# Four layers of graph network on one core: the rows that SP and ACT fetch beside POOL, in one column of every fourth group instead of every second

## The chip, the cores and the metric

The kernel runs on one core of a Trainium2 chip. The metric is the device time of the whole program in microseconds. The profile is of one execution of it.

## The reference, cut to what matters

Four graph layers run one after the other over 12500 nodes and 200000 edges that are sorted by destination. Two of them are attention layers, one sums edge attributes, and the last one has a matrix for each of eight edge types. What the change touches is always the same step: for every edge a row of a table is taken by an index, and the rows of the edges of one destination are summed.

```python
# layer b (attention, 4 heads): a row of h for every edge, weighted, summed by destination
h = (x @ W).reshape(n, H, C)
alpha = a_src[src_a] + a_dst[dst_a] + a_edge
...
out = jax.ops.segment_sum(alpha[:, :, None] * h[src_a], dst_a, num_segments=n)
# last layer: a row of x @ W_rel[type] for every edge, summed by destination
h = jnp.einsum('nd,rdo->rno', x, W_rel)
msg = h[edge_type, src]
agg = jax.ops.segment_sum(msg, dst, num_segments=n)
```

## The kernel before

The program is a row of stages: a graph stage, edges and nodes of layer a, edges and nodes of layer b (the nodes stage also computes the third layer), edges of the relation layer ("rel"), and its nodes. Each engine has its own program for a stage; semaphores set the order between engines, and there is no scheduler: the order on an engine is the order in which the code is written.

**An edges stage.** The edges are laid out as 128 partitions times 1568 columns. 16 columns make a group (GC), so there are 98 groups (NG). `rows` (edge_rows in the trace) has NS slots, six in layer b and in rel, and a group lives in one of them, slot g % NS. For each group, in this order:

1. POOL fills the slot: one indirect DMA per column, which takes 128 table rows by 128 indices. Before it starts on group g it waits until group g - NS, which was in the slot before, is stored, and until group g - NS + 1 is summed (`summed` counts finished groups).
2. DVE turns the rows into running sums along the strands of edges (in layer b also weights, with exponentials by ACT), and signals `summed`.
3. SP stores the whole slot to DRAM (`sums_b`, `sums_rel`), which frees the slot for POOL once it has landed.

**Helped groups.** In layer b and in rel, POOL leaves out the last column of some groups, those in `helped_b`: groups 7, 9, 11, ..., 95, which are 45 of 98. The 128 rows of that column are fetched by SP and ACT, 64 each. This is `Helped.fetch`: it waits for the slot as POOL does, loads up to 32 indices into registers (one TENSOR_LOAD), and then issues one small DMA per row; in the program that is a register operation, a move and the DMA, all on the queue of the issuing engine. Three semaphores (`fetched`, by turns) count rows that have landed, and DVE waits in `Helped.wait` for all 128 of them before it starts on a helped group.

The calls stand in the loops of the engines, behind what the engine does for group g. SP stores group g and then fetches for groups g + 4 and g + 3, 32 rows each; only one of the two is a helped group, so SP fetches 32 rows in every pass. ACT has its exponential and the copy of edge terms in layer b (L1223, L1225), in rel a copy of `keep` (L2144), and then fetches for g + 3 and g + 2 (b) or g + 2 and g + 1 (rel), also 32 rows in every pass. Both engines work in order, so SP's next store stands behind its 32 rows, and ACT's next exponential behind its own.

Lines of the profile: L247 is the register load, L249 and L250 are a row's issue, L1158 and L2113 POOL's indirect DMAs in b and in rel, L1194 and L2128 the stores, L1316 DVE's first instruction on a group in b, L2197 the addition in rel that waits for the rows.

Of the kernel before, what the change touches and what calls it, by code (L numbers as in the profile page):

```python
# [15 lines left out]
P = 128  # L16
# [39 lines left out]
class Steps(Signal):  # L56


    n = 0
# [6 lines left out]
def build(nc, io, n_nodes, n_edges):  # L66
# [59 lines left out]
    def turns(n, depth, slot):  # L126

        return (n - slot + depth - 1) // depth
# [39 lines left out]
    regs_sync, regs_scalar = [], []  # L168
# [31 lines left out]
    def group_columns(ap, g):  # L200

        return ap.rearrange("p (k c) -> p c k", c=NC)[:, g * GS:(g + 1) * GS, :]

    def group_columns_of_heads(ap, g):
        return ap.rearrange("p (k c) h -> p c k h", c=NC)[:, g * GS:(g + 1) * GS, :, :]
# [7 lines left out]
    def every(n, first):  # L213

        return {g: h for h, g in enumerate(range(first, NG - 1, n))}
# [3 lines left out]
        at = [natural(g, LAST) for g in place]  # L219
        return ap[:, at[0]:at[-1] + 1:at[1] - at[0]]  # L220

    helped_b = every(2, 7)

    class Helped:

# [12 lines left out]
        def fetch(self, e, regs, g, p0, n):  # L238

            if g not in self.place:  # L240
                return
            h, s = self.place[g], g % self.NS
            e.wait_ge(*self.stored[s].at(16 * (g // self.NS)))
            e.wait_ge(*self.summed.at(g - self.NS + 2))
            for p in range(p0, p0 + n, len(regs)):
                m = min(len(regs), p0 + n - p)
                e.load(regs[0:m], self.index[h:h + 1, p:p + m])  # L247
                for i in range(m):
                    row = e.snap(regs[i])  # L249
                    e.dma_start(self.rows[p + i:p + i + 1, s, LAST, 0:self.W], self.table[bass.ds(row, 1), :]  # L250
                                ).then_inc(self.fetched[h % 3].sem, 16)

        def wait(self, e, g):
            if g in self.place:
                h = self.place[g]
                e.wait_ge(*self.fetched[h % 3].at(16 * P * (h // 3 + 1)))

    def sum_rows(sums, g):
        return sums[g * GS * NV:(g + 1) * GS * NV, :].rearrange("(t p k) w -> p t (k w)", p=P, k=GK)

    def border_rows(sums):
        return sums[EP:EP + NV, :].rearrange("(p k) w -> p k w", k=GK)
# [831 lines left out]
    def attention_edges(L, sb, dst_l, edge_logit, first, attr=None, feat_dram=None, proj=None):  # L1094
# [13 lines left out]
        helped = Helped(L.name, helped_b if L.AE else {}, helped_src, L.table, L.W, rows, NS, stored, summed)  # L1108
        gathered = [sem_of(f"edges_gathered{i}", helped.all_by_pool(i)) for i in range(NS)]

        def parts(g):

            return [(0, GS)] if g < NG - 1 else [(t, t + 1) for t in range(GS)]
# [54 lines left out]
        def sync(e):  # L1168
            def load(g):
                if attr is not None:  # L1170
                    if g >= NS:
                        e.wait_ge(*stored[g % NS].at(16 * (g // NS)))
                        e.wait_ge(*attr_summed.at(g - NS + 2))
                    e.dma_start(attrs[:, g % NS, :, :], attr[:, g, :, :]).then_inc(attr_loaded[g % NS].sem, 16)
                if feat_dram is not None:
                    if g >= 2:
                        e.wait_ge(*feats_used.at(g - 1))
                    e.dma_start(feats[:, g % 2, :, :], feat_dram[:, g, :, :]).then_inc(feats_loaded[g % 2].sem, 16)

            for g in range(2):  # L1180
                load(g)
            for g in range(NG):
                if g + 2 < NG:
                    load(g + 2)
                if g == NG - 1:
                    crossing.q_load(e)
                    if beside:
                        beside.q_load(e)
                e.wait_ge(*summed.at(g + 1))
                if L.AE:  # L1190
                    e.wait_ge(*terms_copied.at(g + 1))
                if attr is not None:
                    e.wait_ge(*attr_summed.at(g + 1))
                e.dma_start(sum_rows(L.sums, g), rows[:, g % NS, :, :].rearrange("p (t k) w -> p t (k w)", t=GS)  # L1194
                            ).then_inc(stored[g % NS].sem, 16)
                if L.AE:
                    helped.fetch(e, regs_sync, g + 4, 0, P // 4)
                    helped.fetch(e, regs_sync, g + 3, P // 4, P // 4)
            for s in range(NS):
                e.wait_ge(*stored[s].at(16 * turns(NG, NS, s)))  # L1200
            crossing.q_row(e)

        def scalar(e):
            for g in range(NG):
                R = rows[:, g % NS, :, :]
                at = wd[:, g % 2, :, :, :]
                if attr is not None:
                    if g >= 1:
                        e.wait_ge(*attr_summed.at(g))
                    e.activation(keep_now, group_columns(keep[:, :], g), ACT.Copy).then_inc(keep_copied.sem, 1)  # L1210
                for part, (first, end) in enumerate(parts(g)):
                    cols = slice(first * GK, end * GK)
                    e.wait_ge(*for_exp.at(g + part + 1))
                    if H == 1:
                        e.activation(at[:, 0, cols, :], at[:, 0, cols, :], ACT.Exp).then_inc(weight_exped.sem, 1)  # L1215
                        e.activation(factors[:, 1, cols, :], at[:, 1, cols, :], ACT.Exp).then_inc(exped.sem, 1)
                        if part == 0:
                            e.wait_ge(*weight_exped.at(g + 1))
                            for i in range(first * GK, end * GK):
                                done = e.activation(R[:, i, 0:NW], R[:, i, 0:NW], ACT.Copy, scale=wd[:, g % 2, 0, i, :])  # L1220
                            done.then_inc(weighted.sem, 1)
                    else:
                        e.activation(factors[:, :, cols, :], at[:, :, cols, :], ACT.Exp).then_inc(exped.sem, 1)  # L1223
                if L.AE:
                    e.activation(R[:, :, L.A0:L.W].rearrange("p (t k) h -> p t k h", t=GS),  # L1225
                                 group_columns_of_heads(edge_logit[:, :, :], g), ACT.Copy).then_inc(terms_copied.sem, 1)
                    helped.fetch(e, regs_scalar, g + 3, P // 2, P // 4)
                    helped.fetch(e, regs_scalar, g + 2, 3 * P // 4, P // 4)
            crossing.scalar(e)

        def vector(e):
# [133 lines left out]
        def tensor(e):  # L1365
# [6 lines left out]
            crossing.tensor(e)  # L1372

        return Programs(sync, scalar, gpsimd, vector, tensor)

    class NodeSums:
# [706 lines left out]
    def edges_rel_stage(local, own_part):  # L2083
# [10 lines left out]
        helped = Helped("rel", helped_b, helped_rel, table_rel, D, rows, NS, stored, summed)  # L2094
# [29 lines left out]
        def sync(e):  # L2124
            crossing.q_load(e)
            for g in range(NG):
                e.wait_ge(*summed.at(g + 1))
                e.dma_start(sum_rows(sums_rel, g), rows[:, g % NS, :, :].rearrange("p (t k) w -> p t (k w)", t=GS)  # L2128
                            ).then_inc(stored[g % NS].sem, 16)
                helped.fetch(e, regs_sync, g + 4, 0, P // 4)  # L2130
                helped.fetch(e, regs_sync, g + 3, P // 4, P // 4)
            for g in range(NG - NS, NG):
                e.wait_ge(*stored[g % NS].at(16 * (g // NS + 1)))
            e.wait_ge(*crossing.added.at(1))
            e.dma_start(border_rows(sums_rel), crossing.head).then_inc(row_stored.sem, 16)
            e.wait_ge(*row_stored.at(16))

        def scalar(e):
            e.dma_start(w_self[:, :], io["d_self_wT"]).then_inc(self_loaded.sem, 16)
            e.dma_start(b_self[:, :], io["d_self_b"].broadcast_to([P, D])).then_inc(self_loaded.sem, 16)  # L2140
            for g in range(NG):
                if g >= 2:
                    e.wait_ge(*summed.at(g - 1))
                e.activation(ps[:, 4 + g % 2, 0:GC].rearrange("p (t k) -> p t k", t=GS), group_columns(keep[:, :], g), ACT.Copy  # L2144
                             ).then_inc(keep_copied.sem, 1)
                helped.fetch(e, regs_scalar, g + 2, P // 2, P // 4)
                helped.fetch(e, regs_scalar, g + 1, 3 * P // 4, P // 4)

        def tensor(e):
            e.wait_ge(*self_loaded.at(32))  # L2150
# [11 lines left out]
        def vector(e):  # L2162
# [43 lines left out]
            crossing.v_add(e)  # L2206

        return Programs(sync, scalar, gpsimd, vector, tensor)

    def nodes_rel_stage(local, own_part):  # L2210
# [230 lines left out]
```

## Time and profile before

| what | value |
|---|---|
| time, median of 3 runs | 9703.39 us (9676.36 to 9703.77) |
| the profiled execution | 9693.45 us, span 9687.8 us |
| busy in the span | POOL 4960.1 us (51%), DVE 3381.4 (35%), ACT 1027.7 (11%), PE 649.9 (7%) |
| edges of a: first gather to last store | 321.8 to 2557.6 us |
| edges of b | 2933.2 to 6072.8 us |
| edges of rel | 6507.7 to 9535.8 us |

Busy time does not contain the issue of DMAs by SP and ACT, nor register operations; these stand under SPq and ACTq (the queues' sequencers). Some 6 us lie outside the span. The two stages that the change touches take 6168 us of it.

### The profile page before, as it was taken

The numbers are of one execution on the slowest core, as the hardware profiler recorded it, in microseconds if no ns is written. First come the engines' busy times: TensorE is split into PE (matmuls) and PEld (weight loads), VectorE is DVE, ScalarE is ACT, GpSimd is POOL, SyncE is SP. The second block draws the span as 40 slices with busy tenths as digits, with TensorE's granted clock in tenths as the row PEclk, the third lists the DMA queues.
The fourth block names the chain that finished last, engine by engine and source line by source line (L and its number), as shares of the span: only waits on it lengthen the run. The fifth ranks groups of instructions, "written<-read, shape, count | busy, mean of one in ns | idle before, by whom it ended". The sixth has DMA issues, their size and how long they took to land.

```text
span 9687.8 us, 57509 instructions
## 1 busy us (share of the span) xinstructions
PE 649.9 (7%) x2460; PEld 434.8 (4%) x2460; DVE 3381.4 (35%) x6204; ACT 1027.7 (11%) x3093; POOL 4960.1 (51%) x5237
## 2 busy tenths in 40 slices
PE   1100000000240000000000000680000000000000
PEld 1100000000140000000000000340000000000000
DVE  6555555555663322222222222761111111111113
ACT  1222222222120000000000000560000000000000
POOL 5766666666456444444444443326444444444445
PEclk6555555555565555555555555795555555555555
DMA  4455666665533222222222222452222222222222
GB/s 155 149 180 182 207 186 191 192 205 183 175 108 86 72 71 72 69 68 73 70 72 70 72 70 75 166 194 67 67 65 68 68 65 68 68 65 69 68 68 97
DMA packets 344911, 1045.34 MB, mean 108 GB/s; under 512 B 111529, under 2 KB 139564, under 8 KB 306594
## 3 DMA queue, kind: packets, MB, share of 16 engines
q1 hardware_dynamic: 157746, 670.54, 19.3%
q0 software_dynamic: 172192, 365.19, 14.9%
q10 hardware_dynamic: 14544, 5.93, 0.3%
q14 instruction: 409, 3.35, 0.1%
q8 instruction: 20, 0.33, 0.0%
HBM read 527.27 MB, written 513.96 MB: 107 GB/s over the span
## 4 chain that ended last, share of the span: by engine, by line
SPq 37%; issue 31%; DVE 14%; another core or an unknown queue 8%; PE 3%; ACT 2%; POOL 2%; ACTq 1%; DMA 1%; DVEq 0%; POOLq 0%
SPq L250 22%; SPq L249 7%; SPq L247 7%; DVE ps L1281 2%; DVE ps L1256 2%; DVE edge_rows L1286 1%; POOL node_sums L1387 1%; DVE edge_rows L1264 1%; DVE feat_prod L1343 1%; ACT edge_rows L1220 1%; DVE edge_logit L1356 1%; PE ps L2028 1%; ACT hn L1761 1%; ACTq L250 1%
## 5 line engine op out<-in xcount | busy, mean ns | idle before, releaser
L2113 POOL DMA_INDIRECT edge_rows<-table_rel,rel_row x1523 | 1436.7, 943 | 1661.2 <-DMA sums_rel<-edge_rows 1115.6
L1158 POOL DMA_INDIRECT edge_rows<-table_b,src_i x1523 | 1437.2, 944 | 1644.4 <-DMA sums_b<-edge_rows 1173.8
L1158 POOL DMA_INDIRECT edge_rows<-table_a,src_i x1568 | 1479.5, 944 | 707.2 <-issue 484.6
L2197 DVE TENSOR_TENSOR edge_rows<-edge_rows,ps 128x1024 f32<-128x1024 f32 x195 | 238.0, 1220 | 2295.4 <-DMA edge_rows<-table_rel 2215.2
L1286 DVE TENSOR_TENSOR edge_rows<-edge_rows,ps 128x1032 f32<-128x1032 f32 (+1 forms) x390 | 484.2, 1241 | 955.7 <-remote 727.0
L1350 DVE TENSOR_TENSOR edge_rows<-edge_rows,ps 128x2112 f32<-128x2112 f32 (+1 forms) x99 | 230.8, 2332 | 1000.4 <-ACT ps L1223 963.5
L1220 ACT ACTIVATE edge_rows<-edge_rows,weight_decay 128x129 f32<-128x129 f32 x1560 | 492.8, 391 | 210.3 <-issue 210.3
L1281 DVE TENSOR_TENSOR ps<-edge_rows,ps 128x1032 f32<-128x1032 f32 (+1 forms) x390 | 485.6, 1245 | 8.6 <-issue 1.9
L1316 DVE TENSOR_TENSOR z<-edge_rows,dst_logit 128x16 f32<-128x16 f32 (+2 forms) x198 | 39.9, 201 | 1194.1 <-DMA edge_rows<-table_b 1179.2
L1223 ACT ACTIVATE ps<-weight_decay 128x128 f32<-128x128 f32 (+1 forms) x99 | 27.7, 280 | 3034.7 <-DVE weight_decay L1337 1595.5
L2144 ACT ACTIVATE ps<-keep 128x16 f32<-128x16 f32 x98 | 19.6, 201 | 3001.4 <-issue 1558.3
L2182 DVE TENSOR_TENSOR ps<-edge_rows,ps 128x1024 f32<-128x1024 f32 x195 | 239.5, 1228 | 249.4 <-ACT ps L2144 197.5
L886 PE MATMUL ps<-ident,edge_rows 128*128 128x128 f32 x16 | 3.9, 426 | 4543.9 <-DVE edge_rows L2197 2313.5
L1256 DVE TENSOR_TENSOR ps<-edge_rows,ps 128x1024 f32<-128x1024 f32 x195 | 239.0, 1225 | 0.0
L1264 DVE TENSOR_TENSOR edge_rows<-edge_rows,ps 128x1024 f32<-128x1024 f32 x195 | 236.6, 1214 | 0.1
L991 PE MATMUL ps<-ident,edge_rows 128*1 128x128 f32 (+1 forms) x16 | 3.7, 413 | 3166.1 <-DVE edge_rows L1286 3166.1
L886 PEld LDWEIGHTS ps<-ident,edge_rows 128*128 128x128 f32 x16 | 3.1, 224 | 4544.6 <-DVE edge_rows L2197 2313.8
L1387 POOL DMA_INDIRECT node_sums<-sums_b,sum_row x98 | 97.2, 992 | 214.4 <-DVE out_b L1493 171.3
L2028 PE MATMUL ps<-w_rel,own_part 128*128 128x512 f32 x392 | 185.8, 611 | 10.5 <-DVE rel L1943 8.9
L1215 ACT ACTIVATE weight_decay<-weight_decay 128x16 f32<-128x16 f32 (+1 forms) x99 | 21.4, 216 | 1407.9 <-issue 740.3
L991 PEld LDWEIGHTS ps<-ident,edge_rows 128*1 128x1 f32 (+1 forms) x16 | 1.7, 116 | 3167.8 <-issue 3152.4
L1589 POOL DMA_INDIRECT dst_logit_b<-node_logit_b,start_row x98 | 99.0, 1010 | 82.1 <-DVE node_logit_b L422 53.5
(296 smaller groups left out, 3221.8 us busy)
## 6 DMA issues: line engine op xcount, KB each, us to landing
sums_a<-edge_rows SPq DMA_DIRECT2D x98, 2064.0 KB
sums_b<-edge_rows SPq DMA_DIRECT2D x98, 1120.0 KB, 4.2
edge_rows<-in_ea SPq DMA_DIRECT2D x98, 1024.0 KB
sums_rel<-edge_rows SPq DMA_DIRECT2D x98, 1024.0 KB, 3.9
table_rel<-rel SPq DMA_DIRECT2D x98, 512.0 KB
edge_rows<-table_b SPq DMA_DIRECT2D x2880, 0.5 KB
edge_rows<-table_b ACTq DMA_DIRECT2D x2880, 0.5 KB
edge_rows<-table_rel ACTq DMA_DIRECT2D x2880, 0.5 KB
```

The source lines that it names most:

```text
L247: e.load(regs[0:m], self.index[h:h + 1, p:p + m])
L249: row = e.snap(regs[i])
L250: e.dma_start(self.rows[p + i:p + i + 1, s, LAST, 0:self.W], self.table[bass.ds(row, 1), :]).then_inc(self.fetched[h % 3].sem, 16)
L1158: e.indirect_dma_start(out=rows[:, s, i, 0:L.W], out_offset=None, in_=L.table, in_offset=bass.IndirectOffsetOnAxis(ap=src[:, at:at + 1], a ...
L1220: done = e.activation(R[:, i, 0:NW], R[:, i, 0:NW], ACT.Copy, scale=wd[:, g % 2, 0, i, :])
L1256: attr_step.append(then(e.tensor_tensor(old_attr, before(g, t)[:, :, L.W:L.WS], bc(keep_now[:, t, :].unsqueeze(2), [P, GK, D]), ALU.mult)))
L1264: done = e.tensor_tensor(now, now, old_attr, ALU.add)
L1281: done = then(e.tensor_tensor(heads(old), heads(before(g, t)), bc(decay_now.unsqueeze(3), [P, GK, H, C + 1]), ALU.mult))
L1286: done = e.tensor_tensor(now, now, old, ALU.add)
L2028: done = e.matmul(ps[:, 4 + 2 * (j % 2) + h, 0:half * D], own_part[:, j, :], w_rel[:, h * half:(h + 1) * half, :].rearrange("p r d -> p (r ...
L2113: e.indirect_dma_start(out=rows[:, s, i, :], out_offset=None, in_=table_rel, in_offset=bass.IndirectOffsetOnAxis(ap=rel_row[:, at:at + 1], ...
L2182: e.tensor_tensor(old, before, keep_now, ALU.mult).then_inc(step.sem, 1)
```

## The change

`helped_b` becomes every fourth group: 7, 11, ..., 95, which are 23 groups. A new function `share` spreads the rows of a helped group over successive passes. SP takes 16 rows in each of four passes, for groups g + 5, g + 4, g + 3 and g + 2. ACT takes 16 in each of four passes in b, for g + 4 down to g + 1, and 22, 21 and 21 rows in three of four passes in rel, for g + 3 down to g + 1. Of each call only one group is a helped one, so each pass has one register load and its rows. POOL gets the 22 columns in each stage that are no longer helped.

```diff
-    helped_b = every(2, 7)
+    helped_b = every(4, 7)
...
+        def share(self, e, regs, g, p0, sizes):
+
+            for i, n in enumerate(sizes):
+                self.fetch(e, regs, g - i, p0 + sum(sizes[:i]), n)
...
                 if L.AE:
-                    helped.fetch(e, regs_sync, g + 4, 0, P // 4)
-                    helped.fetch(e, regs_sync, g + 3, P // 4, P // 4)
+                    helped.share(e, regs_sync, g + 5, 0, [P // 8] * 4)
...
-                    helped.fetch(e, regs_scalar, g + 3, P // 2, P // 4)
-                    helped.fetch(e, regs_scalar, g + 2, 3 * P // 4, P // 4)
+                    helped.share(e, regs_scalar, g + 4, P // 2, [P // 8] * 4)
...
-                helped.fetch(e, regs_sync, g + 4, 0, P // 4)
-                helped.fetch(e, regs_sync, g + 3, P // 4, P // 4)
+                helped.share(e, regs_sync, g + 5, 0, [P // 8] * 4)
...
-                helped.fetch(e, regs_scalar, g + 2, P // 2, P // 4)
-                helped.fetch(e, regs_scalar, g + 1, 3 * P // 4, P // 4)
+                helped.share(e, regs_scalar, g + 3, P // 2, [22, 21, 21])
```

POOL in layer b, groups 7 to 9 (slots 1 to 3), before. A row is an instruction or a run of equal ones; what it waits for stands in brackets; the first indirect DMA of a group waits for its slot, and the others follow it.

```order
L1158 DMA edge_rows<-table_b,src_i 128x140 [waits edges_summed,edges_stored1]
L1158 DMA edge_rows<-table_b,src_i 128x140 x14
L1158 DMA edge_rows<-table_b,src_i 128x140 [waits edges_summed,edges_stored2]
L1158 DMA edge_rows<-table_b,src_i 128x140 x15
L1158 DMA edge_rows<-table_b,src_i 128x140 [waits edges_summed,edges_stored3]
L1158 DMA edge_rows<-table_b,src_i 128x140 x14
```

The same place now:

```order
L1163 DMA edge_rows<-table_b,src_i 128x140 [waits edges_summed,edges_stored1]
L1163 DMA edge_rows<-table_b,src_i 128x140 x14
L1163 DMA edge_rows<-table_b,src_i 128x140 [waits edges_summed,edges_stored2]
L1163 DMA edge_rows<-table_b,src_i 128x140 x15
L1163 DMA edge_rows<-table_b,src_i 128x140 [waits edges_summed,edges_stored3]
L1163 DMA edge_rows<-table_b,src_i 128x140 x15
```

Group 9 has 16 indirect DMAs instead of 15, and so have 22 groups in each of the two stages.

SP at the start of layer b's edges, before: stores of groups 0 to 3, and then the first pass with rows.

```order
L770 DMA dst_logit<-dst_logit_b 128x6272 [waits normed_stored0,table_logits_stored,normed_stored1,table_stored1,table_stored0,scattered_b,stage_done]
L1194 DMA sums_b<-edge_rows 128x2x1120 [waits edge_terms_copied,edges_summed] x4
L247 TENSOR_LOAD helped_src [waits edges_summed,edges_stored1]
L249 ISA
L250 DMA edge_rows<-table_b 1x140
```

The same place now, stores of groups 0 to 2 ahead of the first pass with rows:

```order
L775 DMA dst_logit<-dst_logit_b 128x6272 [waits normed_stored0,table_logits_stored,normed_stored1,table_stored1,table_stored0,scattered_b,stage_done]
L1199 DMA sums_b<-edge_rows 128x2x1120 [waits edge_terms_copied,edges_summed] x3
L247 TENSOR_LOAD helped_src [waits edges_summed,edges_stored1]
L249 ISA
L250 DMA edge_rows<-table_b 1x140
```

SP's first fetch comes one store earlier (behind three instead of four), and between that load and the next store there are 16 pairs of a register operation and a row's DMA, where there were 32.

## Rows read from the trace of the kernel before

**Rows 1.** Part 4 of the page: the chain that ended last, by line.
```profile
SPq L250 22%; SPq L249 7%; SPq L247 7%; DVE ps L1281 2%; DVE ps L1256 2%; DVE edge_rows L1286 1%; POOL node_sums L1387 1%; DVE edge_rows L1264 1%; DVE feat_prod L1343 1%; ACT edge_rows L1220 1%; DVE edge_logit L1356 1%; PE ps L2028 1%; ACT 
```

**Rows 2.** Part 5: POOL's gathers; busy, mean ns, idle before and its releaser.
```profile
L2113 POOL DMA_INDIRECT edge_rows<-table_rel,rel_row x1523 | 1436.7, 943 | 1661.2 <-DMA sums_rel<-edge_rows 1115.6
L1158 POOL DMA_INDIRECT edge_rows<-table_b,src_i x1523 | 1437.2, 944 | 1644.4 <-DMA sums_b<-edge_rows 1173.8
```

**Rows 3.** Line L250: who waited for its landings (us, times).
```profile
  DVE edge_rows L2197: 2215.2, 45
  DVE z L1316: 1179.2, 44
```

**Rows 4.** Timeline of POOL in b: first and last gather, next first.
```profile
4004.52 0.94 POOL L1158 DMA_INDIRECT edge_rows<-table_b,src_i  x1 [13.52 <-DMA sums_b<-edge_rows]
...
4023.25 0.94 POOL L1158 DMA_INDIRECT edge_rows<-table_b,src_i  x1 [0.30 <-issue]
4038.09 0.94 POOL L1158 DMA_INDIRECT edge_rows<-table_b,src_i  x1 [13.90 <-DMA sums_b<-edge_rows]
```

**Rows 5.** Timeline of SP in b, stretches merged: start, length, rows issued.
```profile
3156.43 0.40 SPq L1194 DMA_DIRECT2D sums_b<-edge_rows  x1
...
4033.56 0.40 SPq L1194 DMA_DIRECT2D sums_b<-edge_rows  x1
...
6029.31 13.53 SPq L250 DMA_DIRECT2D edge_rows<-table_b  x32
6042.94 20.06 SPq L1194 DMA_DIRECT2D sums_b<-edge_rows  x4
```

**Rows 6.** SP in b, windows of 4 us from POOL's first gather, two groups.
```profile
4004.85 3.28 SPq L250 DMA_DIRECT2D edge_rows<-table_b  x7
...
4038.38 3.42 SPq L250 DMA_DIRECT2D edge_rows<-table_b  x8
```

**Rows 7.** SP, same groups: 4 to 22 us, and 22 to 29.
```profile
4008.86 17.03 SPq L250 DMA_DIRECT2D edge_rows<-table_b  x10
4027.29 6.16 SPq L250 DMA_DIRECT2D edge_rows<-table_b  x15
...
4042.32 17.73 SPq L250 DMA_DIRECT2D edge_rows<-table_b  x12
```

**Rows 8.** ACT, second of these groups: 4 to 22 us.
```profile
4042.00 18.05 ACTq L250 DMA_DIRECT2D edge_rows<-table_b  x14
```

**Rows 9.** SP in rel, two groups: first 4 us, and 4 to 22.
```profile
8032.81 3.20 SPq L250 DMA_DIRECT2D edge_rows<-table_rel  x8
8036.38 17.91 SPq L250 DMA_DIRECT2D edge_rows<-table_rel  x14
...
8063.45 2.36 SPq L250 DMA_DIRECT2D edge_rows<-table_rel  x6
8067.23 17.76 SPq L250 DMA_DIRECT2D edge_rows<-table_rel  x11
```

**Rows 10.** SP: the first pass with rows in b; two stores in rel.
```profile
3043.32 87.73 SPq L250 DMA_DIRECT2D edge_rows<-table_b  x22
3130.33 25.99 SPq L250 DMA_DIRECT2D edge_rows<-table_b  x11
...
6727.19 0.69 SPq L2128 DMA_DIRECT2D sums_rel<-edge_rows  x1
...
9520.77 15.41 SPq L2128 DMA_DIRECT2D sums_rel<-edge_rows  x5
```

**Rows 11.** POOL at the start of b: the first gather after a pause.
```profile
3164.48 0.94 POOL L1158 DMA_INDIRECT edge_rows<-table_b,src_i  x1 [32.95 <-DVE edge_rows L1286]
```

**Rows 12.** Line L247: register loads of 32, ns min/median/max.
```profile
L247 SPq TENSOR_LOAD <-helped_src x90: 3960/4101/4311, 3038.8 to 6025.0; - x90
```

**Rows 13.** Timeline of DVE in b: the start of a helped group.
```profile
4034.49 0.23 DVE L1316 TENSOR_TENSOR z<-edge_rows,dst_logit 128x64 f32<-128x64 f32 x1 [27.49 <-DMA edge_rows<-table_b]
```

**Rows 14.** Part 2: busy share of the DMA engines in 40 slices of 242 us.
```profile
DMA  4455666665533222222222222452222222222222
```

## The prediction, made before the run

> **What bounds the kernel now.** I read the chain of waits first. Three lines of one helper hold 36% of the span on SP's queue: L250, L249 and L247, the issue and the register load of single rows [rows 1]. Then the costliest groups. POOL's gathers in b and in rel are busy 1437 us of stages that last over 3000 us each, and they sit idle for 1173.8 and 1115.6 us until a store has landed [rows 2]. So POOL is not the limit: it waits for slots, and the slots wait for SP, whose store stands behind its 32 rows. DVE in turn waits 1179 us (b) and 2215 us (rel) for the landing of those rows [rows 3].
>
> The timelines show one group. POOL's burst is 16 gathers, the first at 4004.52 and the last at 4023.25, so 1.249 us each; then it is idle for 13.9 us until the next slot [rows 4]. SP's stores are the beat. From group 4's store to group 93's there are 89 intervals: 3156.43 to 6042.94 in b, which is 2886.5 us or 32.4 each [rows 5], and 6727.19 to 9520.77 in rel, 2793.6 us or 31.4 each [rows 10].
>
> Why 32 rows take so long is in the windows. In the first 4 us of POOL's burst SP issues 7 and 8 rows [rows 6]. In the next 18 us it issues only 10 and 12, so 1.64 us each, and ACT 14 in its window [rows 7, 8]. From 4027.29, 3.1 us after POOL's last gather has ended, 15 rows take 6.16 us, 0.41 each [rows 4, 7]. With POOL finished a whole pass of 32 takes 13.53 us, 0.42 each [rows 5]. In rel the same windows hold 8 and 6 rows (mean 7), then 14 and 11 (mean 12.5, or 1.44 us each) [rows 9]. So rows are cheap while POOL pauses and for some 4 us after it starts, and three to four times dearer until 3 us after it ends.
>
> The start of b shows what a long burst does. There POOL had six free slots and ran without a pause; SP's first rows came at 22 in 87.73 us, 4.0 each. POOL stopped 32.95 us before 3164.48, which is 3131.5; yet from 3130.33 SP still needed 25.99 us for 11 rows [rows 10, 11]. So something piles up while POOL gathers and takes time to clear: about 3 us after a burst of 20, near 20 us after some 200. What it is the trace does not name.
>
> **What the change removes.** Each SP pass issues 16 rows instead of 32, and ACT 16 (in rel 64 in three of four passes). The register load stays: one per pass.
>
> *The interval in b, first bound.* From a store to the next gather of POOL takes 4.5 us (4033.56 to 4038.09) [rows 4, 5], and within these SP does the store, a wait and the load, 4.1 us for 32 numbers [rows 12]; its rows begin with the burst [rows 6]. Of 16 rows 7.5 go in the first 4 us; the other 8.5 at 1.64 take 13.9; the store can follow at 17.9 and the next burst at 22.4. In rel: 7 in 4 us, 9 at 1.44 take 13.0, the store at 17.0, the next burst at 21.5 (with b's 4.5).
>
> *Second bound, from POOL.* A burst is now 15.75 gathers on average (63 in four groups), 19.7 us. For rows to be fast at the start of a burst the pile must have cleared, which took 3.1 us of pause. That makes 22.8 us. Below it the rows become dear, SP's pass grows, and POOL pauses again: the system should hold itself at or a little above this.
>
> *A wait that comes closer.* In b ACT's last 16 rows for a helped group are now issued in the pass just before it (two before until now). DVE begins 1.0 us after the last row was issued (4033.45, the end of rows 7's middle row; 4034.49 [rows 13]), and ACT's next exponential stands behind that: some 4 us in one of four groups, 1 us per group. Also, g + 5 and g + 4 ask for slots whose stores are one group younger (g - 1 for SP, g - 2 for ACT). SP's is a whole interval old and landed; on ACT such a wait can hold its next exponential, at most the 4.5 us above in one of four groups, another 1.1. In rel ACT's copy needs only group g - 2, so it has a group of slack: nothing, or 1 us by b's row.
>
> I take 24 us in b (22.8, and 1.0 for ACT, rounded up) and 23 in rel. If a burst's beginning isn't fast at all, all 16 rows cost 1.64: by 22.8 us 13.9 are issued, the other 2.1 at 0.42, and the interval is 22.8 + 0.9 + 4.5 = 28.2 in b; in rel 15.8 by then, 22.9 + 4.5 = 27.4. That is the upper bound. The lower is 22 in both, between the two bounds above with the cheaper ends.
>
> *The register load of 16 numbers* has no row. It lies between half, 2.05 us, and the 4.1 of 32 numbers; I take 4.1, the only length on SP. The 2 us between are worth at most 2 × 178 intervals, 356 us, but then the pile is the limit (22.8), so most would go into waiting. The Trainium skill, "DMA: Bandwidth & Descriptors", section "Latency and other measured facts", gives a register load a floor of about 0.6 us; an estimate with that page's floor would put 16 numbers at 0.6 + 3.5/2, 2.35 us, and would take the forecast towards the lower end. No run here shows it yet.
>
> **What it adds.** 22 gathers in each stage, 1.249 us each, 27 us: in the 19.7 us above, and hidden as long as POOL pauses (13.9 us now). If POOL never paused they would lie on the path.
>
> *The start.* SP's first pass comes one store earlier, with POOL still in its first run. 16 rows at 4.0 and 4.8 us of store and load make 69 us; in that time POOL gets a further slot, so the second pass is the same, 138 in all. Now the first pass takes 118 (4.8, and rows from 3043.32 to the store at 3156.43 [rows 5, 10]), and the pass without rows ahead of it a group's gathers, about 20: also 138. I count no gain.
>
> **Sum.** b: 2886.5 - 89 × 24 = 750. rel: 2793.6 - 89 × 23 = 747. Together 1497, against the profiled execution's own 9693.45 (span 9687.8, about 10 below the median of 9703): 8196, and I say 8190. Stages a, nodes and graph stay.
>
> **The rivals.**
>
> *POOL becomes the bound* (0.05). If rows stayed cheap under a running POOL, the interval would be the burst, 19.7: 2886.5 + 2793.6 - 178 × 19.7 = 2174 us less, 7520. For it: SP's pass ends at 17 to 18 us. Against it: 4.0 us a row when POOL doesn't pause [rows 10].
>
> *The pile hardly clears* (0.11): intervals of 28 to 32 because bursts now follow each other closely. At 30 the gain is 5680 - 5340 = 340: 9353. For it: 11 dear rows after POOL had stopped. Against it: at 30 POOL pauses 10 us, and 3 were enough after a burst of this length.
>
> *Slower* (0.04). One mechanism: at the start of a stage the pile was dear for both engines over 100 us. If short pauses never clear it, a row costs more than half of what 32 allowed. The change loses from (32.4 - 4.8)/16 = 1.73 us a row on, averaged over the pass, against 0.86 now and about 1.1 forecast. At 2.0 the intervals are 36.8 and 36.8: 89 × (4.4 + 5.4) = 872 slower, 10565. Against it: so long an interval gives POOL 17 us of pause, in which rows cost 0.41.
>
> *It moves nothing* (0.02). If the transfers, and not their issue, were the limit, it would not matter which engine starts them, and the time would stay at 9690. The DMA engines are busy two tenths in these stages [rows 14], so I give it little. The Trainium skill has that rule ("DMA: Bandwidth & Descriptors", "Issuing engines are not separate DMA queues"): starting DMAs on several engines saves only the time to initiate them, which it calls usually small against the transfer. By that rule, this rival; the trace disagrees, with a pass of 28 us for 32 rows of issue.
>
> **How the numbers follow.** The forecast's case has 0.78 and reaches from 22 in both (5680 - 178 × 22 = 1764 less, 7929) to 28.2 and 27.4 (5680 - 4948 = 732 less, 8961). I cut its sparse upper end and allow some of the first rival: 7850 to 8800. All cases but the last two are faster by more than 0.3% (29 us, about what a measurement of this kernel can tell from no change): faster 0.94, same 0.02, slower 0.04.
>
> **What the profile after should show.** Stores 24 and 23 us apart in the middle of the stages. POOL's idle time until a store lands down from 1174 and 1116 to some 400 and 300 us. DVE's wait for landed rows well down. SP's rows still fast first and dear later, some 1.1 us on average. 1545 gathers in each stage at 1.25. Register loads on SP between 2 and 4.1 us. Stage a as before.
>
> It would be wrong if rows don't become cheap again between bursts (stores over 28 us apart), if one engine (ACT in b) turns out slower than SP, so that SP waits for the sums, or if rows stay cheap under POOL (stores 20 us apart, POOL without pauses).

## The result, and the profile after

| | before | after |
|---|---|---|
| time, median of 8 runs each | 9699.61 us (9676.36 to 9713.21) | 8614.37 us (8585.89 to 8629.78) |
| the profiled execution | 9693.45 us | 8615.48 us, span 8610.5 |
| store of group 4 to store of group 93, b | 2886.5 us, 32.4 per interval | 2304.2 us, 25.9 |
| the same, rel | 2793.6 us, 31.4 | 2289.2 us, 25.7 |

The ratio is 0.8883 [0.8869, 0.8896]: faster by 11.2%, 1085 us, where the prediction's sum had 1497. The profiled executions differ by 1078 us, and the intervals between stores by 582.3 and 504.4, 1086.7 together: the whole gain is in the beat of the two stages, as forecast, but an interval is 25.9 and 25.7 us long and not 24 and 23. Those 1.9 and 2.7 us, 89 times each, are 410 us, nearly all of what the sum missed (8615 - 8196 = 419). The time lies in the stated range, 7850 to 8800, but its upper part was there for another case, a burst whose beginning isn't fast at all; that it holds this one is luck.

Part 4 of the page, the chain by line. What answers to [rows 1]:

```profile
ACTq L250 11%; SPq L250 7%; ACTq L249 4%; DVE ps L1284 3%; SPq L249 3%; DVE ps L1259 3%; DVE edge_rows L1289 2%; SPq L247 2%; ACTq L247 2%; POOL node_sums L1390 2%; DVE edge_rows L1267 1%; ACT edge_rows L1224 1%; DVE edge_logit L1359 1%; PE ps L2031 1%
```

SP's three lines had 36%; now they have 12, and the same lines on ACT have 17. The two engines do the same number of rows in a pass of b, and in rel ACT does more in three of four. Still, SP does not wait for ACT. All that SP waited for in the 89 intervals of b and of rel (3163 to 5467 us, 6143 to 8432; us in total, times, longest) is:

```profile
SPq L1199 <- DVE edge_rows L1289: 1.0, 1, 1.0
...
SPq L2131 <- DVE edge_rows L2198: 0.3, 1, 0.3
```

So SP's queue is full: its own work, the rows above all, sets the intervals.

Part 5, POOL's gathers, and who waited for the rows (us, times). What answers to [rows 2, 3]:

```profile
L2116 POOL DMA_INDIRECT edge_rows<-table_rel,rel_row x1545 | 1457.7, 943 | 1136.0 <-DMA sums_rel<-edge_rows 571.6
L1163 POOL DMA_INDIRECT edge_rows<-table_b,src_i x1545 | 1459.0, 944 | 1060.8 <-issue 452.8
```

```profile
  DVE z L1319: 684.8, 23
  DVE edge_rows L2198: 230.7, 23
```

The gathers cost what they did, 1545 in each stage. DVE's wait for rows fell from 1179 to 685 us and from 2215 to 231. But POOL still stands idle for long. The waits of POOL in the middle of b, 3160 to 5470 us, and of rel, 6140 to 8435 (us in total, times, longest):

```profile
POOL edge_rows L1163 <- issue: 404.4, 1325, 0.7
POOL edge_rows L1163 <- DVE edge_rows L1289: 355.7, 40, 20.2
POOL edge_rows L1163 <- DMA sums_b<-edge_rows: 252.3, 21, 28.5
...
POOL edge_rows L2116 <- DMA sums_rel<-edge_rows: 571.6, 48, 27.0
```

"Issue" is the 0.3 us between two gathers of one burst. The real pauses are 355.7 + 252.3 = 608 us in 61 waits in b (44 of them longer than 0.8 us), and 571.6 us in 48 waits in rel. There are 89 intervals, so POOL pauses about once in two groups. The timelines of SP and of POOL in b show what it does instead:

```profile
4233.91 0.40 SPq L1199 DMA_DIRECT2D sums_b<-edge_rows  x1
4237.43 7.40 SPq L250 DMA_DIRECT2D edge_rows<-table_b  x16
4244.92 0.67 SPq L1199 DMA_DIRECT2D sums_b<-edge_rows  x1
4248.68 35.28 SPq L250 DMA_DIRECT2D edge_rows<-table_b  x16
4284.06 0.39 SPq L1199 DMA_DIRECT2D sums_b<-edge_rows  x1
4287.59 6.58 SPq L250 DMA_DIRECT2D edge_rows<-table_b  x16
4294.28 0.39 SPq L1199 DMA_DIRECT2D sums_b<-edge_rows  x1
```

```profile
4238.46 0.94 POOL L1163 DMA_INDIRECT edge_rows<-table_b,src_i  x1 [10.66 <-DMA sums_b<-edge_rows]
...
4275.90 0.94 POOL L1163 DMA_INDIRECT edge_rows<-table_b,src_i  x1 [0.31 <-issue]
4291.61 0.94 POOL L1163 DMA_INDIRECT edge_rows<-table_b,src_i  x1 [14.77 <-DVE edge_rows L1289]
```

Read them side by side. After a pause of 10.66 us all 16 rows go in 7.40 us (0.46 each), and SP's next store follows 11.0 us after the one before. Now two slots are free. POOL starts at 4238.46 and gathers without a stop until 4276.84: 31 gathers, two groups. SP's next pass lies under that long burst and takes 35.28 us, 2.2 a row on average: from one row to the next it takes 2.1 to 2.5 us at first and up to 4.2 later on, and 0.42 once POOL has stopped. Meanwhile POOL runs out of slots and pauses 14.77 us (the sum that it also waits for comes last); the next pass is cheap again (6.58 us), and so on. Stores come by turns some 10.5 and 39 to 44 us apart through nearly all of b, and some 15 and 36 in rel.

The two first passes of b and the register loads:

```profile
3026.19 0.36 SPq L1199 DMA_DIRECT2D sums_b<-edge_rows  x1
...
3096.54 0.69 SPq L1199 DMA_DIRECT2D sums_b<-edge_rows  x1
...
3162.69 0.40 SPq L1199 DMA_DIRECT2D sums_b<-edge_rows  x1
```

```profile
L247 SPq TENSOR_LOAD <-helped_src x92: 15/2955/3660, 3026.7 to 5467.4; - x92
```

The first two passes take 70.4 and 66.1 us, 136.5 together. A load of 16 numbers has a median of 2.96 us on SP, where 32 took 4.10 [rows 12].

### The profile page after: what moved, and what is told of

Its sections match the earlier page's. It is cut to its first block, busy times and chain, and to the rows that moved or that the text cites. A ratio compares the mean times of both kernels' runs of the same rounds, so it can differ in the third digit from the quotient of the medians.

```text
span 8610.5 us, 40605 instructions
## 1 busy us (share of the span) xinstructions
PE 646.4 (8%) x2460; PEld 431.2 (5%) x2460; DVE 3380.0 (39%) x6204; ACT 1027.7 (12%) x3093; POOL 5005.0 (58%) x5281
## 4 chain that ended last, share of the span: by engine, by line
issue 34%; DVE 19%; ACTq 17%; SPq 12%; another core or an unknown queue 9%; PE 3%; ACT 3%; POOL 3%; DMA 1%; DVEq 0%; POOLq 0%
ACTq L250 11%; SPq L250 7%; ACTq L249 4%; DVE ps L1284 3%; SPq L249 3%; DVE ps L1259 3%; DVE edge_rows L1289 2%; SPq L247 2%; ACTq L247 2%; POOL node_sums L1390 2%; DVE edge_rows L1267 1%; ACT edge_rows L1224 1%; DVE edge_logit L1359 1%; PE ps L2031 1%
## 5 line engine op out<-in xcount | busy, mean ns | idle before, releaser
L2116 POOL DMA_INDIRECT edge_rows<-table_rel,rel_row x1545 | 1457.7, 943 | 1136.0 <-DMA sums_rel<-edge_rows 571.6
L1163 POOL DMA_INDIRECT edge_rows<-table_b,src_i x1545 | 1459.0, 944 | 1060.8 <-issue 452.8
L2031 PE MATMUL ps<-w_rel,own_part 128*128 128x512 f32 x392 | 184.5, 608 | 10.5 <-DVE rel L1946 8.9
L560 POOL DMA_INDIRECT dst_logit_a<-node_logit_a,start_row x98 | 98.8, 1008 | 78.9 <-ACT node_logit_a L410 47.4
```

The source lines that it names most:

```text
L1163: e.indirect_dma_start(out=rows[:, s, i, 0:L.W], out_offset=None, in_=L.table, in_offset=bass.IndirectOffsetOnAxis(ap=src[:, at:at + 1], a ...
L2031: done = e.matmul(ps[:, 4 + 2 * (j % 2) + h, 0:half * D], own_part[:, j, :], w_rel[:, h * half:(h + 1) * half, :].rearrange("p r d -> p (r ...
L2116: e.indirect_dma_start(out=rows[:, s, i, :], out_offset=None, in_=table_rel, in_offset=bass.IndirectOffsetOnAxis(ap=rel_row[:, at:at + 1], ...
```

## The experiments

What was open: why intervals of 25.9 and 25.7. The theory that fits the timelines is *pairing*: a cheap pass brings two stores close together, POOL gets two slots, and the double burst makes the next pass dear; the pause is long, but comes only once in two groups. Against it stood three others. *ACT's deadline*: ACT's last rows for a group are now issued in the pass just before it, and L250 on ACTq leads the chain (SP's waits above already speak against it). *The transfer*: the rows are held up on their way and not at issue, so fewer instructions per row would not help. *The count alone*: the interval only follows the number of rows, however they are placed. Eight kernels were run. All change the kernel after; the ratio of each is to the kernel before on the same chip, as is 0.8883 of the change. Intervals are means from group 4's store to group 93's, b and rel.

| kernel | time, us | ratio | intervals |
|---|---|---|---|
| the change | 8614.37 | 0.8883 [0.8869, 0.8896] | 25.9 / 25.7 |
| e1_none: nobody helps POOL | 7907.67 | 0.8166 [0.8153, 0.8180] | 22.1 / 22.2 |
| e2_old_split: every fourth, 32 rows in two passes | 8768.82 | 0.9056 [0.9041, 0.9072] | 27.1 / 26.2 |
| e3_every8: every eighth group | 8296.14 | 0.8569 [0.8555, 0.8583] | 24.7 / 23.3 |
| e4_fixed_row: no register per row | 7936.17 | 0.8202 [0.8188, 0.8216] | 22.7 / 23.1 |
| e5_single_bursts: SP's store waits for POOL | 8578.65 | 0.8748 [0.8729, 0.8768] | 25.4 / 25.1 |
| e6_sp_only: SP fetches all 128 rows | 9374.28 | 0.9566 [0.9544, 0.9587] | 30.5 / 28.8 |
| e7_pause4: as e5, for POOL's 14th gather | 8187.66 | 0.8444 [0.8430, 0.8459] | 23.4 / 23.1 |
| e8_pause2: as e5, for POOL's 12th gather | 8671.92 | 0.8937 [0.8921, 0.8953] | 26.4 / 25.8 |

The kernel before took 9679.81 us beside e1 to e4, 9809.50 beside e5 and e6, and 9695.84 beside e7 and e8; each of these sets ran on a chip of its own. So e5 and e6 are compared by their ratios, and their intervals, on a chip 1.1% slower for the kernel before, only roughly.

**e1_none.** No group is helped; POOL gathers all 16 columns.

```diff
-        helped = Helped(L.name, helped_b if L.AE else {}, helped_src, L.table, L.W, rows, NS, stored, summed)
+        helped = Helped(L.name, {}, helped_src, L.table, L.W, rows, NS, stored, summed)
...
-        helped = Helped("rel", helped_b, helped_rel, table_rel, D, rows, NS, stored, summed)
+        helped = Helped("rel", {}, helped_rel, table_rel, D, rows, NS, stored, summed)
```

> No group is helped: POOL gathers all 16 columns of all 98 groups in both stages, SP and ACT fetch nothing. Theory A (the issue of single rows by SP and ACT, dear while POOL gathers, sets the beat): POOL is left as the bound, a group takes its 16 gathers at 1.249 us, 20.0 us, with no pauses for slots. The 89 intervals between stores that are now 25.9 us (b) and 25.7 us (rel) become 20.0 to 20.5, and the first two of 70 us become 20: about 8614 - 89 x 11.3 - 190 = 7420 to 7520 us. Theory B (the helped rows are needed: POOL alone is slower than the helped stages, or something behind it is, such as the landing of gathers or the stores): the time rises above the change's 8614 us.

Measured: 7907.67 us, the fastest kernel of all, with intervals of 22.1 and 22.2 us. The direction holds: the rows that SP and ACT fetch cost more than they save. The size does not. POOL now never waits for a slot, and its groups of gathers in two windows of 100 us of b, 2960 to 3060 and 4000 to 4100 (busy us, mean ns, idle before), are:

```profile
L1163 POOL DMA_INDIRECT edge_rows<-table_b,src_i x81 | 76.4, 944 | 24.7 <-issue 24.7
...
L1163 POOL DMA_INDIRECT edge_rows<-table_b,src_i x73 | 76.6, 1050 | 24.9 <-issue 24.9
```

81 gathers in the first window, 73 in the second (and 72 in 3160 to 3260). In both stages the first 180 gathers, some 225 us, come 1.25 us apart, and all later ones 1.40 on average; 16 × 1.40 is 22.4, about the interval. So POOL is held up too when it doesn't pause. Whether by the same thing as the rows of SP and ACT is not shown.

**e2_old_split.** Every fourth group, but its rows as before the change: 32 per engine in each of two passes.

```diff
-                    helped.share(e, regs_sync, g + 5, 0, [P // 8] * 4)
+                    helped.share(e, regs_sync, g + 4, 0, [P // 4] * 2)
...
-                    helped.share(e, regs_scalar, g + 4, P // 2, [P // 8] * 4)
+                    helped.share(e, regs_scalar, g + 3, P // 2, [P // 4] * 2)
```

The same two lines change in rel, with g + 4 and g + 2.

> Every fourth group as in the change, but its rows split as before: 32 rows per engine in each of two passes, none in the other two, and the deadlines of before (ACT's last share two groups ahead in layer b instead of one). Theory A: the number of rows in four groups is the same, so the beat stays within some 2 us of the change's 25.8: 8450 to 8950 us, rather slower, as a pass of 32 rows runs longer into POOL's burst. Theory C (the change lost part of the forecast gain to the closer deadline of ACT's last rows): faster than the change by about 1 us per group in b, 8500 us or less.

Measured: 8768.82 us. Half as many rows without the even spreading give 911 us (from the 9679.81 beside it); the spreading adds some 155 (8768.82 - 8614.37; 168 by the ratios). ACT has here the deadline it had before the change, and the time is longer, not shorter. As the split of the rows changed too, this alone does not clear *ACT's deadline*; that SP never waits in the change does. SP's stores in b are 64, 33, 0.5 and 10 us apart, over and over: two passes with rows, two without.

**e3_every8.** One column of every eighth group, spread over four passes as in the change.

```diff
-    helped_b = every(4, 7)
+    helped_b = every(8, 7)
```

> Every eighth group, else as the change: in four of eight passes 16 rows per engine (in rel 21 or 22 on ACT in three), in the others none, so half of the rows. Theory A: the beat lies between the change's 25.8 us and POOL's 20: 22 us, about 8614 - 178 x 3.8 - 40 = 7900 us. Theory B: no faster than the change.

Measured: 8296.14 us, between the change and no help, but 400 us behind what was expected. In the four groups without rows SP stores at once and POOL gets several slots; the passes that follow lie under a still longer burst (95 gathers from 4216.85 on, 119 us) and take 62.64 and 32.26 us for 16 rows, the third and cheap one 6.86:

```profile
4247.63 62.64 SPq L250 DMA_DIRECT2D edge_rows<-table_b  x16
...
4319.36 32.26 SPq L250 DMA_DIRECT2D edge_rows<-table_b  x16
...
4355.36 6.86 SPq L250 DMA_DIRECT2D edge_rows<-table_b  x16
```

With half the rows of the change an interval is 1.2 and 2.4 us shorter; the number of rows alone does not set it.

**e4_fixed_row.** Each row is fetched from a fixed place of the table, so that its register operation and its move disappear, and with them the register loads. It leaves out the choice of the row by its index; number and size of the transfers stay.

```diff
-                    row = e.snap(regs[i])
-                    e.dma_start(self.rows[p + i:p + i + 1, s, LAST, 0:self.W], self.table[bass.ds(row, 1), :]
+                    e.dma_start(self.rows[p + i:p + i + 1, s, LAST, 0:self.W], self.table[p + i:p + i + 1, :]
```

> As the change, with the same number of row transfers and of register loads, but each row is taken from a fixed place of the table instead of the one in the register, so the register operation and the move of each row go (the rows are not those of the edges). Theory A in the form that each instruction on SP's and ACT's queues is held up while POOL gathers, whatever it does: a dear row falls from some 2 us to about 0.7 to 1, the passes to 16 us or less, and the beat goes near POOL's 20 us: 7500 to 7900 us. Theory D (the row's transfer is what is held up, by the DMA engines or their queues): 16 transfers take as long as before, and the time stays within 150 us of 8614.

Measured: 7936.17 us, 678 less than the change (660 by the ratios) with as many DMAs, and 36 above the upper end of what was expected. The times of L249 (ns, min/median/max), which is the row's DMA in this kernel, and three passes of SP's timeline:

```profile
L249 SPq DMA_DIRECT2D edge_rows<-table_b x1472: 2/700/1427, 3033.0 to 5125.8; - x184
```

```profile
4206.31 21.00 SPq L249 DMA_DIRECT2D edge_rows<-table_b  x16
...
4232.21 18.90 SPq L249 DMA_DIRECT2D edge_rows<-table_b  x16
...
4254.61 4.51 SPq L249 DMA_DIRECT2D edge_rows<-table_b  x16
```

A dear row costs 1.2 to 1.3 us instead of 2.2, a cheap one 0.28 instead of 0.46; 0.7 to 1 were expected for a dear one. From one row to the next it takes 4.2 us in the dear stretches of the change and 1.40 for most rows here, with three instructions and with one. So the price hangs on the instructions that a row needs, and many of them are held up, in the median for 0.70 us. *The transfer* as the limit falls: SP does not wait for a row to land before it stores. (That all passes read the same few rows of the table is a difference that was not tested by itself.) The Trainium skill ("DMA: Bandwidth & Descriptors", section "Issuing engines are not separate DMA queues") says that DMAs from any engine end up on the same 16 DMA engines, and that the time to initiate one is usually small beside it. Here it is not: with the same 1472 rows per engine and stage in both kernels, leaving out two issue instructions of three, and the loads, changes the time by 678 us.

**e5_single_bursts.** SP's store of group g also waits until POOL's gathers of group g + 5 have landed. Nothing but a wait is added; POOL can't run two bursts on end.

```diff
+                    if g + 5 < NG - 1:
+                        e.wait_ge(*gathered[(g + 5) % NS].at(helped.by_pool[g + 5]))
                 e.dma_start(sum_rows(L.sums, g), rows[:, g % NS, :, :].rearrange("p (t k) w -> p t (k w)", t=GS)
```

> The change, and SP stores group g only when POOL's gathers of group g + 5 have landed as well, so that POOL always pauses between two bursts, at least for a store's 4 us; no row and no gather less. Theory P (in the change two stores come 10 us apart, free two slots, and POOL runs two bursts of 19.7 us without a pause, in which a pass of 16 rows costs 35 us instead of some 15; it is this pairing that holds the beat at 25.8 instead of the 23.5 forecast): with single bursts the rows are cheap at the start of each, and the beat is a burst, the landing of its last gather (some 2 us) and 4.5 us from store to gather, 24 to 26 us, with even intervals instead of 43 and 10. Time 8300 to 8650 us: about as fast as the change or a little faster although only a wait was added. Rival (the sum of rows and gathers sets the beat, however it is ordered): the wait comes on top, the beat goes to 28 us or more, time over 8950 us, with passes of SP that still take over 25 us.

Measured: ratio 0.8748 [0.8729, 0.8768] against the change's 0.8883 [0.8869, 0.8896]: faster, though the only edit is a wait. Timelines of SP and POOL:

```profile
4240.48 8.35 SPq L250 DMA_DIRECT2D edge_rows<-table_b  x16
4262.28 0.40 SPq L1201 DMA_DIRECT2D sums_b<-edge_rows  x1
4265.82 8.11 SPq L250 DMA_DIRECT2D edge_rows<-table_b  x16
4286.88 0.40 SPq L1201 DMA_DIRECT2D sums_b<-edge_rows  x1
```

```profile
4240.92 0.95 POOL L1163 DMA_INDIRECT edge_rows<-table_b,src_i  x1 [6.30 <-DMA sums_b<-edge_rows]
4266.76 0.95 POOL L1163 DMA_INDIRECT edge_rows<-table_b,src_i  x1 [6.12 <-DMA sums_b<-edge_rows]
```

No pass takes 35 us now. Both of these are near 8, and SP stands idle for 13 us ahead of each store; over all 89 intervals of b a pass takes 11.8 us (21.1 at most), and SP is idle for 9.9. The stores come evenly, nearly all 24.2 to 26 us apart. That is *pairing*, shown: with single bursts passes are cheaper. What is left is the pause, longer than it need be: the wait for the last landing, the store and its landing take 6.2 us.

**e6_sp_only.** ACT fetches nothing, SP 32 rows in every pass.

```diff
-                    helped.share(e, regs_sync, g + 5, 0, [P // 8] * 4)
+                    helped.share(e, regs_sync, g + 5, 0, [P // 4] * 4)
...
-                    helped.share(e, regs_scalar, g + 4, P // 2, [P // 8] * 4)
```

The same in rel, where ACT's call goes too.

> The change, but ACT fetches nothing: SP issues 32 rows in each pass, all 128 of a helped group in its four passes. Theory A with a price per engine: SP has the same pass as before the change, the beat goes back to 30 to 33 us, 9300 to 9800 us, and ACT has no part in it. Theory S (SP and ACT share what they are held up by, so that one alone issues faster): 32 rows by SP alone take about as long as 16 by each, the beat stays at 25 to 28 us, 8500 to 9000 us.

Measured: 9374.28 us, intervals of 30.5 and 28.8 us. b is close to where it was before the change, with as many rows on SP (32.4), and rel 2.6 us better (31.4). SP's mean pass of 32 rows goes from 27.5 to 25.4 us in b and from 26.9 to 24.3 in rel. That looks like a price by the rows of one engine alone, but much of such a pass lies behind the burst, where rows are cheap in both kernels. Under a burst SP alone issues more. From POOL's first gather at 4214.89, the first 4 us and the next 18:

```profile
4215.11 3.62 SPq L250 DMA_DIRECT2D edge_rows<-table_b  x9
4219.11 17.98 SPq L250 DMA_DIRECT2D edge_rows<-table_b  x20
```

With ACT issuing beside it, SP had 7 and 8 rows, and then 10 and 12 [rows 6, 7]. So the rows of both engines count for the price. The passes of e7 in b say the same: 7.2 us on average for the 22 in which ACT issues nothing, 14.0 for the 63 in which ACT issues 12 rows or more.

**e7_pause4 and e8_pause2.** As e5, but SP's store waits for an earlier gather of group g + 5, the 14th (e7) or the 12th (e8), which counts on a semaphore of its own. POOL's pause is then shorter by the gathers that are left. DVE waits for that semaphore too; to make room for it, semaphores of other stages are used a second time.

```diff
+            return self.near[g % self.NS] if self.place and i == 13 else gathered[g % self.NS]
...
+                    if g + 5 < NG - 1:
+                        e.wait_ge(*helped.nearly(g + 5))
```

> As the run with single bursts, but SP's store waits for the landing of the fourteenth gather of group g + 5 instead of the last, so that POOL's pause between bursts shrinks from 6.2 us by the one or two gathers left, 1.25 us each, to 4 to 5 us. Theory A with the sizes of the forecast (3 us of pause clear what a burst of 20 us piles up): rows stay cheap at the start of a burst, passes of 8 to 15 us, and the beat falls with the pause from 25.2 to 23.2 to 24; time 200 to 350 us below that of the run with single bursts, and below the change. Rival (some 6 us of pause are needed): rows get dear, passes over 20 us, and the beat stays at 25 us or goes up.

> The same with the twelfth gather, three or four before the end: a pause of 1 to 2.5 us. Theory A: less than the 3 us that clear the pile, so it grows from burst to burst, rows cost 1.6 us and more, passes run over the burst, and the beat comes back to 24 to 26 us, with uneven intervals. If the beat still falls, to 22 us, the pile matters less than said, and the forecast's 23 to 24 was missed by the pairing of bursts alone.

Measured: e7 8187.66 us, e8 8671.92. SP and POOL of e7:

```profile
4222.95 6.96 SPq L259 DMA_DIRECT2D edge_rows<-table_b  x16
4242.82 0.40 SPq L1212 DMA_DIRECT2D sums_b<-edge_rows  x1
4246.43 11.63 SPq L259 DMA_DIRECT2D edge_rows<-table_b  x16
4266.17 0.39 SPq L1212 DMA_DIRECT2D sums_b<-edge_rows  x1
4269.97 16.57 SPq L259 DMA_DIRECT2D edge_rows<-table_b  x16
4289.76 0.39 SPq L1212 DMA_DIRECT2D sums_b<-edge_rows  x1
```

```profile
4223.94 0.94 POOL L1174 DMA_INDIRECT edge_rows<-table_b,src_i  x1 [4.05 <-DMA sums_b<-edge_rows]
4247.32 0.94 POOL L1174 DMA_INDIRECT edge_rows<-table_b,src_i  x1 [4.94 <-DMA sums_b<-edge_rows]
4270.87 0.94 POOL L1174 DMA_INDIRECT edge_rows<-table_b,src_i  x1 [3.89 <-DMA sums_b<-edge_rows]
```

and of e8:

```profile
4229.73 12.50 SPq L259 DMA_DIRECT2D edge_rows<-table_b  x16
...
4250.70 24.48 SPq L259 DMA_DIRECT2D edge_rows<-table_b  x16
...
4278.82 6.55 SPq L259 DMA_DIRECT2D edge_rows<-table_b  x16
```

```profile
4230.69 0.94 POOL L1174 DMA_INDIRECT edge_rows<-table_b,src_i  x1 [12.08 <-DMA sums_b<-edge_rows]
4251.84 0.94 POOL L1174 DMA_INDIRECT edge_rows<-table_b,src_i  x1 [1.49 <-DMA sums_b<-edge_rows]
4286.42 0.94 POOL L1174 DMA_INDIRECT edge_rows<-table_b,src_i  x1 [16.16 <-DVE edge_rows L1302]
```

With pauses near 4 us nearly every pass still fits into the burst (12.1 us on average in b, 21.5 at most), and stores come every 23.4 us. With pauses of 1.5 us the pass behind takes 24.48 us, longer than the burst; a pause of 16 us follows, and the unevenness is back (intervals of 21, 32 and 28), though POOL pauses after every group. So in this kernel a pause of about 4 us is enough, and one of 1.5 is not. The pause is not all: in e4 the passes at 4206.31 and 4232.21 are dear from the first row, though POOL had paused for 3.51 and 6.69 us; SP's rows begin there 1.6 and 1.1 us behind POOL's first gather, in the passes of e7 about 1 us ahead of it. That difference was not tried.

## Why the prediction was right and where it failed

**Right: the beat.** SP's stores set the time of both stages, and the gain of 1078 us in the profiled execution is the gain in the intervals between them, 1087.

**Failed: "the system should hold itself at or a little above this"**, the step that turned the second bound, 22.8 us, into the interval. Bursts were taken as single ones, each followed by just the pause that is needed. The kernel swings instead. The forecast's first bound had 7.5 rows in the first 4 us of a burst and charged the rest at 1.64 us; but after a pause of 10.66 us all 16 go in 7.4 us. The store that follows so early gives POOL a second slot, the double burst of 38 us makes the next pass cost 35 us, and the long pause behind it makes the pass after that cheap again. Measured 25.9 and 25.7 for 24 and 23: 410 of the 419 us by which the sum was off. e5 and e7 show the cause: with single bursts made sure by a wait, the interval is 25.4 and 25.1 at pauses of 6.2 us, and 23.4 and 23.1 at about 4. e8 is the other half: bursts are single there too, but with pauses of 1 to 1.5 us after many of them the interval is 26.4 and 25.8. So it is the pause behind each burst that counts, and the change has one only behind about every second. Mis-sized with it was the price: 1.64 us a row was the mean over a window of a burst, with 32 rows on each engine. In the change the price runs from 0.42 to 4.2 us, by how long POOL has been running and by what the other engine issues.

**Borne out, not pinned down: how long the pile takes to clear.** 3.1 us after a burst was read from [rows 4, 7]; pauses of mostly 3.5 to 5 us do (e7), and 1 to 1.5 do not (e8). Between these nothing was tried. e7, which is what the forecast took for granted, has the forecast's interval in rel, 0.6 us less than it in b, and 8187.66 us.

**Wrong with it: POOL's waits and the price of a row.** 400 and 300 us of waiting for stores were forecast; POOL pauses 608 (only 252 of it for stores, the rest for sums) and 572 us. Rows cost (7.40 + 35.28) / 32 = 1.33 us over a pair of passes, and 1.37 over all passes of b, not 1.1.

**ACT's nearer deadline** was charged 1 us in b. No run shows it by itself. It does not explain the miss: SP waited 1.0 us in all of b for a sum, and with the same deadline e7 runs at 23.4. So the sign that SP would wait for ACT did not come. ACT counts in another way, by its rows beside SP's (e6, e7).

**Right: the start.** 69 us were forecast for each of the first two passes of a stage, without a gain; measured 70.4 and 66.1 in b, 67.7 and 71.4 in rel.

**The register load** lay inside its bounds, 2.05 to 4.1 us: 2.96 us on SP in b, 2.64 in rel. The estimate from the Trainium skill's floor ("DMA: Bandwidth & Descriptors", section "Latency and other measured facts"), 2.35 us, was nearer to these than the 4.1 that was taken. That is no part of the miss: 1.1 us less in every interval would have pushed the forecast further down.

**The rivals.** *POOL becomes the bound* would have been wrong even in its own case: e1 shows that POOL without pauses needs 22.1 us for a group of 16 gathers, so about 21.8 for 15.75, and not 19.7. *It moves nothing* and *Slower* are out by the time. *The pile hardly clears* is nearest to what happened in its effect, but not in its reason: the pile does clear, and POOL's own doubled burst brings it back.

## What to carry to other kernels

When two engines feed each other through slots and each is slowed by the other's work, do not take the mean state for the state: look whether the beat is even. A list of intervals (10, 39, 10, 44) told in one look what no sum of busy time did, and an added wait that kept the beat even was worth 427 us (e7 against the change, with the kernel before within 4 us beside both). And ask first whether the help is worth its price: a single-row DMA took three instructions on its queue, and leaving these rows to POOL (e1, 7907.67 us) was faster than every way of placing them that was tried.

## What the runs showed of the hardware that was not expected

- POOL's gathers of 128 rows come 1.249 us apart in bursts with pauses between. Without a pause they keep 1.25 for the first 180, some 225 us, and then come 1.40 apart on average, in b and in rel (e1); in the windows shown the mean of one goes from 944 to 1050 ns.
- While POOL gathers, instructions on SP's and ACT's queues are held up again and again: a row's DMA for 0.70 us in the median where it is the row's only instruction (e4), and moves that only write a register for up to 1.4 us too (L250 of the change).
- The held-up time grows with the length of POOL's run: 16 rows took 7.40 us after a pause, 35.28 under 31 gathers, and 62.64 in a pass that began 31 us after the start of a run of 119 us in e3.
- What it is that piles up stays open. POOL's transfers are not it. After the first run of b in the kernel before, POOL's queue has no packet between 3133 and 3155 us, and rows are still 4.2 us apart until 3151:

```profile
3134.53 13.30 SPq L250 DMA_DIRECT2D edge_rows<-table_b  x4
```

- e4 says that it is met per instruction, e6 and e7 that the rows of SP and ACT both add to it, e1 that POOL alone slows down as well. Gathers of another size, which would show whether rows or instructions of POOL count, were not tried.
